# A decoder layer of two attentions and an FP4 feed-forward: full slots in a new order, GpSimd's large fills later, the weight quantiser in single steps

### What is the reference?

```python
x = _layernorm(x + _L0_attn_ref(x, ...))                     # scores from Q, W_cross, shifts, gate; softmax; @ Wo.T + bo
x = _layernorm(x + _L0_xattn_ref(x, ctx, ctx, mask, ...))    # softmax((x Wq)(ctx Wk)^T / 4, masked) (ctx Wv) @ Wo.T
def fp4_linear(x, w):
    return jnp.einsum('bsk,nk->bsn', fp4_quant_dequant(x), fp4_quant_dequant(w))
x = _layernorm(x + fp4_linear(jax.nn.silu(fp4_linear(x, w_gate)) * fp4_linear(x, w_up), w_down))
```

### Which lines change?

Ramp, full slots and drain become written lists for each engine; the rings read the same lists. The lists of ramp and drain keep the order of before, but for the weight quantiser. The full slots have another order on all engines, and the ring of other products with them. GpSimd's fills of mask_t, aV, move_a, move_x and xV come behind the block diagonal, and the mask step on VectorE and the first copy of V on ScalarE wait for them. A step of the weight quantiser no longer waits for its own end; the next step waits for it. In the ramp, parts 2 and 3 stand at the end of slot -1, 4 and 5 at that of slot 0, 6 and 7 at that of slot 1.

```diff
+    MISC_ORDER: ... "A.mT", "X.xT", "k", "v", ... "A.out", "K0", "A.att", ... "V2", "X.o", "A.xT", "X.mT", "V1", "A.q"
-    MISC_ORDER: ... "A.mT", "k", "X.xT", "v", ... "A.out", "A.att", "K0", ... "V2", "X.mT", "A.xT", "X.o", "V1", "A.q"
 # GpSimd, prep
-                for tile in (ident, identb, causal4, shift_a, move_x, move_a, negeye):
+                for tile in (ident, identb, causal4, shift_a, negeye):
...
+                pool.wait_ge(diag_ready, 2)
+                pool.memset(mask_t_i[0:H], 0).then_inc(large, 1)
+                pool.memset(aV[:], 1.0).then_inc(large, 1)
+                for tile in (move_a, move_x):
+                    pool.memset(tile[:], 0.0).then_inc(large, 1)
+                pool.wait_ge(large, 4)
+                for tile in (move_a, move_x):
+                    pool.affine_select(out=tile[:], ...).then_inc(large, 1)
+                pool.memset(xV[:], 1.0).then_inc(large, 1)
+                pool.wait_ge(large, 7)
 # VectorE
             def masks():
                 dve.wait_ge(w_mask, 32)
+                dve.wait_ge(large, 7)
...
+                quant_step(k, v, v, 1.0, P, 0, nb, lambda ins: ins.then_inc(c_quantw, 1),
+                           lambda: dve.wait_ge(c_quantw, 8 * f + k), lambda ins: ins.then_inc(wfq, 1))
 # VectorE, ramp: the end of slot -1
+                ctxk_lo(at[-1], at[0], 1)
+                xq_lo_(at[-1], at[0])
+                quant_weight(2, 0)
...
+                quant_weight(3, 8)
+                max_self(at[0], at[1], 0)
 # TensorE, the first and last third of a full slot (- before, + after)
-  down; turned_cross(0,2); turn_max A.mT; k; turn X.xT; pv_cross(0,0) (0,1); turned_self 0; v; gate 0; pv_self 0; scores_cross 0
+  down; turn_max A.mT; turned_cross(0,2); turn X.xT; k; v; turned_self 0; gate 0; up 0; scores_cross 0; pv_cross(0,0) (0,1); pv_self 0
...
-  X.out; K1; scores_cross 7; X.att; V2; turn_max X.mT; A.xT; X.o; V1; A.q
+  X.out; K1; scores_cross 7; X.att; V2; X.o; A.xT; turn_max X.mT; V1; A.q
```

More of the change, by code:

```diff
@@ L44, with uses @@
 HEAD_PAIRS = [(8 * g + n, 8 * g + 4 + n) for g in range(BIG) for n in range(GH)]
+def uses(text):
+    out = []
+    for use in text.split():
+        slot, label = use.split(":")
+        out.append((slot if slot.isalpha() else int(slot), label))
+    return out
+SCORE_IN = uses("-1:A0 -1:A1 -1:A2 -1:A3 0:A0 0:A1 0:A2 0:A3 0:X0 0:X4 0:X1 0:X5 0:X2 0:X6 0:X3 0:X7 0:X8 0:X12 0:X9 0:X13 "
+             "0:X10 0:X14 0:X11 0:X15 1:A0 1:A1 1:A2 1:A3 1:X0 1:X4 1:X1 1:X5 1:X2 1:X6 1:X3 1:X7 1:X8 1:X12 1:X9 1:X13 "
+             "1:X10 1:X14 1:X11 1:X15 2:A0 2:A1 2:A2 2:A3 2:X0 2:X4 2:X1 2:X5 2:X2 2:X6 2:X3 2:X7 2:X8 2:X12 2:X9 2:X13 "
+             "2:X10 2:X14 2:X11 2:X15")
@@ L51 @@
[L51 to L67, removed]
+MISC_IN = uses("prep:wq prep:bq -2:q -2:k -2:v once:bo -1:q -1:A.mT -1:k -1:v -1:A.out -1:A.att -1:K0 -1:A.o -1:V0 -1:K1 "
[5 rows of a table added]
+MISC_OUT = uses("14:hT1 14:hT0 14:down 14:A.mT 14:X.xT 14:gate0 14:up0 14:gate1 14:up1 14:A.out 14:A.att 14:K0 14:A.o 14:V0 "
[4 rows of a table added]
@@ L90, in par, with steady, __init__ @@
         return self.c % 2
[L93 to L100, removed]
-class Ring:
[L107 to L118, removed]
-    def at(self, slot, label):
[L122 to L128, removed]
+def steady(order):
+    return [(i, label) for i in range(FIRST, LAST + 1) for label in order]
+class Ring:
+    def __init__(self, uses, full, taken):
+        self.full, self.taken = full, taken
+        self.places = {use: n for n, use in enumerate(uses)}
+        assert len(self.places) == len(uses)
+    def at(self, slot, label):
+        n = self.places[slot.c if isinstance(slot, Batch) else slot, label]
+        return n % 2, n // 2
     def wait_free(self, eng, slot, label, after=()):
-        bank, _ = self.at(slot, label)
-        need = {}
-        for x, more in [(label, 0)] + [(x, 1) for x in after]:
+        bank, before = self.at(slot, label)
+        need = {bank: before}
+        for x in after:
             p, before = self.at(slot, x)
[L137 to L141, removed]
+            need[p] = max(need.get(p, 0), before + 1)
+        for p, count in need.items():
+            if count > 0:
                 eng.wait_ge(self.taken[p], count)
@@ L348, in decoder_layer, with run @@
         block = ctx.enter_context(nc.Block())
-        def run(eng, prep, after, slot):
+        at = {n: Batch(n) for n in range(-2, B + 3)}
+        def run(prep, ramp, slot, drain):
             prep()
-            for i in range(-2, B + 3):
-                slot(Batch(None, i))
-                after(i)
+            ramp()
+            for i in range(FIRST, LAST + 1):
+                slot(Batch(i))
+            drain()
         def wait_if(eng, s, value):
@@ L499, in _, with ramp @@
-            run(sp, prep, after, slot)
+            def ramp():
+                put_q(at[-2], at[0])
+                put_k(at[-2], at[0])
+                get(at[0], aq_dram, aQ, aq_out, aq_in, apv_done)
+                get(at[0], ak_dram, aK, ak_out, ak_in, apv_done)
+                load_xT(Batch(1))
+                load_ctx(Batch(0))
+                load_wx()
+                load_wd()
+                load_wxo()
+                put_q(at[-1], at[1])
+                put_k(at[-1], at[1])
+                get(at[1], aq_dram, aQ, aq_out, aq_in, apv_done)
+                get(at[1], ak_dram, aK, ak_out, ak_in, apv_done)
+                next_xT(at[-1])
+                next_x(at[-1])
+                put_xk(at[0])
+                put_xq(at[-1], at[0])
+                get(at[0], xk_dram, xK, xk_out, xk_in, xpv_done)
+                get(at[0], xq_dram, xQ, xq_out, xq_in, xpv_done)
+                next_ctx(at[-1])
+                put_q(at[0], at[2])
+                put_k(at[0], at[2])
+                get(at[2], aq_dram, aQ, aq_out, aq_in, apv_done)
+                get(at[2], ak_dram, aK, ak_out, ak_in, apv_done)
+                next_xT(at[0])
+                next_x(at[0])
+                put_xk(at[1])
+                put_xq(at[0], at[1])
+                get(at[1], xk_dram, xK, xk_out, xk_in, xpv_done)
+                get(at[1], xq_dram, xQ, xq_out, xq_in, xpv_done)
+                next_ctx(at[0])
+                put_q(at[1], at[3])
+                put_k(at[1], at[3])
+                get(at[3], aq_dram, aQ, aq_out, aq_in, apv_done)
+                get(at[3], ak_dram, aK, ak_out, ak_in, apv_done)
+                next_xT(at[1])
+                next_x(at[1])
+                put_xk(at[2])
+                put_xq(at[1], at[2])
+                get(at[2], xk_dram, xK, xk_out, xk_in, xpv_done)
+                get(at[2], xq_dram, xQ, xq_out, xq_in, xpv_done)
+                next_ctx(at[1])
+                put_q(at[2], at[4])
+                put_k(at[2], at[4])
+                get(at[4], aq_dram, aQ, aq_out, aq_in, apv_done)
+                get(at[4], ak_dram, aK, ak_out, ak_in, apv_done)
+                next_xT(at[2])
+                next_x(at[2])
+                put_xk(at[3])
+                put_xq(at[2], at[3])
+                get(at[3], xk_dram, xK, xk_out, xk_in, xpv_done)
+                get(at[3], xq_dram, xQ, xq_out, xq_in, xpv_done)
+                next_ctx(at[2])
@@ L500, in _, with drain @@
+            def drain():
+                store(at[11])
+                put_xk(at[15])
+                put_xq(at[14], at[15])
+                get(at[15], xk_dram, xK, xk_out, xk_in, xpv_done)
+                get(at[15], xq_dram, xQ, xq_out, xq_in, xpv_done)
+                store(at[12])
+                store(at[13])
+                store(at[14])
+                store(at[15])
+            run(prep, ramp, slot, drain)
             for s in y_out:
@@ L612, in _, with ramp @@
-            run(pool, prep, after, slot)
+            def ramp():
+                residual(at[0])
+                diagonal(at[-1], at[0], 0, False)
+                diagonal(at[-1], at[0], 1, False)
+                diagonal(at[-1], at[0], 2, False)
+                diagonal(at[-1], at[0], 3, False)
+                power(0, at[0])
+                shifts(0, at[0])
+                keep_x1(at[0])
+                residual(at[1])
+                diagonal(at[0], at[1], 0, False)
+                diagonal(at[0], at[1], 1, False)
+                diagonal(at[0], at[1], 2, False)
+                diagonal(at[0], at[1], 3, False)
+                power(0, at[1])
+                shifts(0, at[1])
+                diagonal(at[0], at[0], 0, True)
+                diagonal(at[0], at[0], 1, True)
+                diagonal(at[0], at[0], 2, True)
+                diagonal(at[0], at[0], 3, True)
+                keep_x1(at[1])
+                residual(at[2])
+                diagonal(at[1], at[2], 0, False)
+                diagonal(at[1], at[2], 1, False)
+                diagonal(at[1], at[2], 2, False)
+                diagonal(at[1], at[2], 3, False)
+                power(0, at[2])
+                shifts(0, at[2])
```

(289 more changed lines are left out.)

1477 lines of the change are left out of this document (1031 added, 446 removed), and 9 rows, old and new, of tables (MISC_IN, MISC_OUT).

### What did one profiled run look like?

The page is one execution under the profiler, slowest core; times in us unless marked ns, Lnnn a source line. Parts: engine busy times, 40 slices in busy tenths (PEclk is TensorE's granted clock), DMA queues, the critical chain, the costliest instruction groups (busy, mean ns, idle before and its releaser), DMA issues.

```text
span 707.8 us, 16166 instructions
## 1 busy us (share of the span) xinstructions
PE 605.7 (86%) x5682; PEld 385.0 (54%) x5682; DVE 539.2 (76%) x1555; ACT 291.4 (41%) x717; POOL 211.8 (30%) x286
## 2 busy tenths in 40 slices
PE   0567677879899999999999999999999999997874
PEld 0444444545656565656666666656665665554442
DVE  8674768769588787969696969696969697979563
ACT  0123234445445444454544544544444454542310
POOL 8021232141415151414242423333241415122000
PEclk9868688999999999999999999999999999998976
DMA  6343425150425252424243434343433424130000
GB/s 172 109 138 106 131 58 157 45 169 20 139 66 156 65 155 60 136 66 133 76 122 96 104 111 107 107 108 113 110 113 85 136 73 128 33 103 2 7 7 6
DMA packets 64464, 67.78 MB, mean 96 GB/s; under 512 B 11696, under 2 KB 55936, under 8 KB 64384
## 3 DMA queue, kind: packets, MB, share of 16 engines
q1 hardware_dynamic: 64384, 66.75, 33.2%
HBM read 39.72 MB, written 27.00 MB: 94 GB/s over the span
## 4 chain that ended last, share of the span: by engine, by line
DVE 43%; PE 40%; issue 13%; ACT 2%; DMA 1%; SPq 1%; DVEq 0%; POOL 0%; POOLq 0%
PE misc L1313 13%; DVE junk L926 5%; PE prob L1253 5%; PE misc L1305 4%; DVE qt L831 3%; PE xpv L1294 3%; DVE amax L918 3%; DVE qt L825 3%; PE score L1239 3%; DVE qt L833 3%; PE misc L1374 3%; DVE qt L835 3%; PE prob L1248 2%; DVE qt L828 2%; PE apv L1282 2%
## 5 line engine op out<-in xcount | busy, mean ns | idle before, releaser
L926 DVE CUSTOM_DVE_ANT_0 junk<-score,maskbias 112x375 bf16<-112x375 f32 x256 | 130.0, 545 | 59.8 <-PE score L1239 57.1
L568 POOL TENSOR_TENSOR rstd<-veps,half 112x1 f32<-112x1 f32 x48 | 30.0, 625 | 346.3 <-DVE veps L987 346.3
L655 ACT ACTIVATE xP<-prob 128x448 f32<-128x448 f32 (+1 forms) x192 | 94.9, 539 | 87.1 <-PE prob L1253 69.1
L1313 PE MATMUL misc<-wguT,xqT 128*112 128x352 f32 x256 | 87.4, 466 | 0.8 <-ACT xqT L618 0.5
L563 POOL TENSOR_TENSOR move_a<-mT,negeye 16x448 bf16<-16x448 f32 x64 | 61.4, 976 | 79.7 <-ACT mT L618 79.7
L563 POOL TENSOR_TENSOR move_x<-mT,negeye 16x448 bf16<-16x448 f32 x64 | 58.6, 932 | 48.3 <-ACT mT L618 48.3
L1313 PEld LDWEIGHTS misc<-wguT,xqT 128*112 128x112 f32 x256 | 43.7, 177 | 24.6 <-issue 3.4
L1374 PE MATMUL misc<-wdT,hqT 128*112 128x256 f32 x192 | 53.9, 428 | 1.5 <-ACT hqT L618 1.5
L1253 PE MATMUL prob<-move_x,shift_x 128*128 128x448 bf16 x192 | 54.1, 364 | 0.0
L1239 PE MATMUL score<-xK,xQ 64*128 64x375 f16 x256 | 43.1, 332 | 11.7 <-DVE xmax L926 9.7
L1294 PE MATMUL xpv<-xP,xV 128*32 128x112 f32 (+1 forms) x1536 | 50.3, 263 | 0.5 <-ACT xP L655 0.4
(11 more groups left out here) (163 smaller groups left out, 1139.9 us busy)
## 6 DMA issues: line engine op xcount, KB each, us to landing
xk_dram<-xk_parts SPq DMA_DIRECT2D x64, 192.0 KB, 3.1
xK<-xk_dram SPq DMA_DIRECT2D x16, 768.0 KB, 4.5
ctxT_s<-in_ctxT SPq DMA_DIRECT2D x16, 375.0 KB, 5.2
aq_dram<-aq_parts SPq DMA_DIRECT2D x64, 64.0 KB, 3.1
ak_dram<-ak_parts SPq DMA_DIRECT2D x64, 64.0 KB, 2.1
aQ<-aq_dram SPq DMA_DIRECT2D x16, 256.0 KB, 2.8
aK<-ak_dram SPq DMA_DIRECT2D x16, 256.0 KB, 3.0
xq_dram<-xq_parts SPq DMA_DIRECT2D x64, 64.0 KB, 2.1
```

Of the source, the lines that this page charges most:

```text
L655: act.activation(xP[0:KEYS[c], g % 2, c], prob[m][0:KEYS[c], 0:GH * S].rearrange("p (h q) -> p h q", h=GH), ACT.Exp).then_inc(probs.taken[ ...
L926: dve.tensor_tensor_reduce(junk[:, m], score[m][0:S, 0:SC], maskbias[:], 1.0, -3.0e38, ALU.add, ALU.max, xmax[:, b.par, h:h + 1]).then_inc ...
L1313: mm = pe.matmul(misc[m][0:rows_, 0:cols], actT(c), weightT(c), start=(c == 0), stop=(c == DT - 1))
```

### What were the times without the change?

| | |
|---|---|
| time, median of 3 (lowest to highest) | 711.29 us (710.65 to 711.88) |
| profiled execution, its span | 709.58 us, 707.8 us |
| TensorE busy | 605.7 us (86%) |
| VectorE busy | 539.2 us (76%) |
| ScalarE busy | 291.4 us (41%) |
| GpSimd busy | 211.8 us (30%) |
| TensorE busy in 25 to 50, 75 to 100, 270 to 310 us | 12.54, 19.76, 38.31 us |
| VectorE busy in the same | 22.25, 19.08, 32.41 us |
| chain that ended last | VectorE 43%, TensorE 40%, issue 13% |

### Did it help?

New time over old: 1.0099, so slower.

The changed kernel takes 718.08 us (717.60 to 718.52) against 710.97 us (710.43 to 711.88) for the kernel before: 7.1 us slower, a ratio of 1.0099 with a 95% interval from 1.0081 to 1.0116. The forecast was 707.5 us, with a range from 697 to 718.

A forecast was written before the change was run, and what follows sets the result against it. The prediction took the ramp, where VectorE's own work ends last, and the eleven full slots, where TensorE is nearly always busy, to decide the time. Its terms, -3 + 7 - 8 = -4 us, gave 707.5 us, range 697 to 718.

The forecast's parts named there:

- The start: Preparation before the first attention: mixt and sig shrink to some 0.3 us, VectorE starts the weight quantiser about 3 us sooner, -3 us.
- The ramp: Slots before the full ones: weight parts 2 to 7 in blocks cost 32 us, about 25 us leave the path, +7 us.
- The full slots: Eleven slots with TensorE nearly always busy: the new order saves two thirds of 12 us of its waits, -8 us.
- the prediction's own way to the other side: Full slots gain nothing as waits move to another bank, quantiser blocks still cost 7 us: 715 us; slower given 0.33.

### Why was the prediction wrong?

The change made the kernel 7.1 us slower, 718.08 against 710.97 us, and the main cause is the place of the weight quantiser in the ramp, the slots ahead of those in which all stages run. Six of its eight parts stood inside three slots of the ramp, spread between VectorE's other steps; now they stand in three blocks behind these slots, and the next slot's row maxima, on which TensorE waits, come behind the block. With the six parts put back inside the slots and all else of the change kept, the kernel took 699.1 us; with the blocks alone put into the kernel before it took 728.01 us against 712.2 us.

- **The start: three microseconds forecast, 3.75 measured.** The forecast was that two small VectorE instructions, 4.30 and 2.65 us long beside GpSimd's selects and fills, shrink to 0.3 us, and that the masks' wait for the fills leaves 3 us of the 6.3. They shrank to 0.29 and 0.17 us, the block diagonal came 6.5 us sooner, the first row maximum 3.75 us. The fills moved alone made the kernel 2.5 us faster (ratio 0.9965, 0.9947 to 0.9982).
- **The ramp: +7 us forecast, +17.9 measured; this is the step that failed.** The forecast was 32 us for the blocks, less 25 us that leave the path. The blocks were sized well: they last 31.9 us. What failed is the other side: "The five qt lines hold 23.7% of the chain's 130 us, 31 us; less some 6 for the first two parts, about 25 us leave the path".

  The qt lines are five of the quantiser's nine steps. The reading of the chain holds by two slips that cancel: 2.7 us of these lines quantise activations, and the closing products of the weight parts, 3.6 us, were not counted, so that 26.0 us of the six parts stand on it. But the chain names at each moment only the work that ended last; it does not say how far behind the next path ends.

  With the six parts left out of the changed kernel, its span was 681.7 us; with them inside the slots 695.8 us. So they cost 14.1 us there, not 25, and 25 us could not leave. That other work ended only a little earlier and took their place is inferred from this; the parts were not left out of the kernel before. In blocks they cost 35.0 us (span 716.7 us). The difference is 20.9 us. More work on VectorE is not the reason: in the four ramp slots it is busy for 67.7 us without the parts, 104.8 us with them inside the slots and 96.6 us with the blocks, so they cost more in the place where VectorE works less on them.

  Against the 20.9 us stand 3.0 us that the ramp's slots gained otherwise: with the parts inside they took 141.4 us in place of 144.4 us. Of these, 2.5 us lie in the first slot, which the late fills alone shorten by 1.6 us, though they lengthen the next by 2.5 us; TensorE's waits for ScalarE's copies of the turned weights, 2.1 us in the old ramp, are no longer listed. What makes the 3 us was not tried alone and stays open. In the kernel before, the blocks alone made the four slots 18.4 us longer.
- **A cost that the prediction did not have: TensorE's clock.** In the waits behind the blocks it fell to its lower level, 1.2 of 2.4 GHz: the same two matmuls took 0.54 us ahead of the 13.2 us wait and 1.09 us behind it, and the granted clock in the slots 0, 1 and 2 is 0.67, 0.79 and 0.91 in place of 0.78, 0.91 and 1.00. Extra matmuls in these waits gave back some 4 us (ratio 1.0041 in place of 1.0099), with an uncertainty of 2 to 3 us, though they add work. The Trainium skill, "TensorE: Matmul & The Clock Gate", "Part 1: The HAM clock gate", says that the clock has these two levels and is granted by how busy the engine has been. The two durations, one twice the other, agree with the two levels.
- **The full slots: -8 us forecast, -5.1 measured, and not by the mechanism named.** Two thirds of 12 us of TensorE's waits were to vanish. The two named waits did vanish (9.4 us of two products for the residuals, 2.7 us for the copy xattT), but waits on xV, x1T, the feed-forward's residual and the row maxima took their place: 12.6 us in eleven slots where it had been 12.9. That waits only move was the prediction's own way to the other side, so that the gain has its sign and came near its size is luck. The gain itself goes with the new order: the eleven slots take 399.20, 399.24 and 398.73 us in the changed kernel, with the parts put back inside and with them left out, and 404.34, 404.33 and 404.4 us in the kernel before, with the blocks alone and with the late fills alone. By the engine's times it came from elsewhere: TensorE's busy time fell by 3.1 us (387.06 to 383.93) and its idle time by 2.0 us (17.28 to 15.27). The largest change in a busy group, from the groups of before and then of after (busy us, mean ns), is that of the cross attention's 64-row matmuls. Their number and their length are the same, yet they cover less time by themselves, which is read here as more of them running at the same time as others:

```profile
L1248 PE MATMUL prob<-xQ,xK 64*128 64x112 f16 x536 | 29.3, 210 | 0.0
```

```profile
L1955 PE MATMUL prob<-xQ,xK 64*128 64x112 f16 x536 | 24.2, 209 | 0.0
```

Which move of the new order did this was not tried.

The sum in spans: -3.75 at the start, +20.9 for the blocks, -3.0 for the rest of the ramp, -5.1 in the full slots, together +9.0 us against 8.9 us measured. The forecast was -4 us; of the 12.9 us between them 10.9 lie in the ramp. These are single executions. From the medians the blocks cost 19.0 us (718.08 and 699.1 us).

### What carries over to other kernels?

A share of the chain is no price: what a step costs in its place is known only from a run without it (here 14.1 us for work that held some 25 us of the chain). Background work that fills an engine's gaps in small pieces should stay in small pieces; gathered ahead of something that another engine waits for, it cost all of its time here, 35.0 us for blocks of 31.9 us, and it let TensorE's clock fall, which the slot behind paid for. A change of several parts hides its gains: with the six parts left inside the slots this one was 1.85% faster than the kernel before (ratio 0.9815, 0.9776 to 0.9854).

### What did the runs show of the hardware that was not expected?

In these rows GpSimd held VectorE back by the kind of the two instructions, not by their size. In the kernel before, the first mixt multiply, whose two inputs lie in SBUF, took 4.30 us, from 7.24 to 11.54 us, beside GpSimd's selects; the second one, of the same kind and size, took 0.29 us in the midst of a GpSimd fill that only writes:

```profile
7.87 1.78 POOL L531 TENSOR_SCALAR_AFFINE_SELECT move_x<-move_x 128x1792 bf16<-128x1792 bf16 x1
...
11.63 0.94 POOL L536 MEMSET aV<- 112x1024 f32 x1
11.90 0.29 DVE L859 TENSOR_TENSOR mixt<-lag,shift_s 128x128 f32<-128x128 f32 x1
```

sig, a tensor_scalar within SBUF, took 2.65 us, as long as the xV fill beside it. In the changed kernel a copy out of PSUM took 0.16 us while such a fill began:

```profile
13.35 1.58 POOL L600 MEMSET move_x<- 128x1792 bf16 x1
```

```profile
13.32 0.16 DVE L1217 COPY bq_s<-misc 128x2 f32<-128x2 f32 x1 [2.81 <-PE misc L1881]
```

The same is seen in the ramp's quantiser: in the kernel before, a tensor_scalar of 256 columns inside slot 0 took 1.73 us (from 98.41 us) beside four GpSimd multiplies (97.30 to 100.94 us); in the changed kernel's block, with no GpSimd instruction beside it, the same step took 0.23 us (from 108.60 us).

The Trainium skill, "SBUF — State Buffer", "Who interferes with whom", says that a VectorE instruction with two SBUF inputs contends with a GpSimd instruction that reads SBUF and not with one that only writes it. The two mixt multiplies, 4.30 and 0.29 us, agree. The same section of the Trainium skill says that copies, casts and tensor_scalar can run in a two-port mode, that VectorE then contends with GpSimd, and that whoever issues first blocks the other for the whole instruction. The 2.65 us of sig beside a fill of 2.65 us agree.
